# Six products in place of nine for the last tile's v and the v bias in a normalised window attention

### What does this kernel compute?

```
x: (B, T, N, C) = (4, 32, 98, 384) float32, H = 12 heads of hd = 32
def _gn(v):                       # 32 groups of 12 channels, over T and N of one batch
    g = v.reshape(B, T, N, 32, 12)
    return ((g - mean(g)) / sqrt(var(g) + 1e-5)).reshape(v.shape)
def _L0_conv_ref(x):              # attention over T inside each position n
    q, k, v = split(x @ w_qkv.T)
    attn = softmax(where(causal, -inf, q k^T * hd ** -0.5))
    return (attn v) @ w_proj.T + b_proj
return x + _L0_conv_ref(_gn(x))
```

### What does the change do?

The unit ("v", LAST, 0) gets a stationary operand of its own, `tail`, of four bands of 32 columns: the last tile's tokens hi, the same tokens lo, the mean hi, the mean lo. It is multiplied by w_hi and by w_lo, three chunks each: six matmuls. The bands of the result, rows 0-31, 32-63, 64-95 and 96-127, are partial sums: v is the sum of the first two, the bias the sum of the last two. ScalarE copies one band of each sum to SBUF (two copies in place of three, both to other partitions than they come from), VectorE adds the other band (two new instructions, ahead of its group 0), and the bias then stands in rows 96 to 127 of v_bias; three DMAs spread it. GpSimd makes `tail` in four instructions in place of two. The term x_lo·w_lo is now there too, which the three passes leave out.

```diff
-        xs = [sb(f"x_{s}", [P, KC, BIAS_N + OWN_TOKENS + FILL_N], F32R) for s in ("hi", "lo")]
+        xs = [sb(f"x_{s}", [P, KC, BIAS_N + OWN_TOKENS], F32R) for s in ("hi", "lo")]
+
+        tail = sb("tail", [P, KC, 4, T], F32R)
...
 # SyncE
-            sp.wait_ge(v_bias_kept, 1)
-            sp.dma_start(v_bias[0:T, :], v_bias[T:2 * T, :]).then_inc(v_bias_spread, 16)
+            sp.wait_ge(tail_added, 1)
+            for q in range(QUADS - 1):
+                sp.dma_start(v_bias[T * q:T * q + T, :], v_bias[P - T:P, :]).then_inc(v_bias_spread, 16)
...
 # TensorE, product(unit)
                     if before[0] == "y":
                         pe.wait_ge(y_added, added_count(before))
+                    elif before == ("v", LAST, 0):
+                        pe.wait_ge(tail_added, 2)
                     else:
...
                 if unit == ("v", LAST, 0):
 
-                    pe.wait_ge(fill_split, 1)
+                    pe.wait_ge(tail_step, 4)
+                    for wi in range(2):
+                        for k in range(KC):
+                            pe.wait_ge((w_hi, w_split)[wi], w_count(kind, k, 0))
+                            mm = pe.matmul(dst, tail[:, k, :, :].rearrange("p s n -> p (s n)"), ws[wi][:, 2, k, :],
+                                           start=wi + k == 0, stop=wi == 1 and k == KC - 1)
+                    mm.then_inc(acc_done, 1)
+                    return
...
 # ScalarE, keep(unit)
                     if i == LAST:
 
-                        for at in (slice(T, 2 * T), slice(2 * T, P)):
-                            a = act.copy(v_bias[at, :], src[at])
-                        a.then_inc(v_bias_kept, 1)
-                    else:
-
-                        wait(act, attended, i - 2)
+
+                        act.copy(v_bias[P - T:P, :], src[2 * T:3 * T]).then_inc(tail_copied, 1)
+                        a = act.copy(v_of(i)[0:T, :], src[T:2 * T])
+                        a.then_inc(tail_copied, 1)
+                        return
+                    wait(act, attended, i - 2)
...
 # VectorE, behind keep_bias of the prologue, ahead of group 0
+            terms = acc_of(("v", LAST, 0))[0]
+            dve.wait_ge(tail_copied, 1)
+            dve.tensor_tensor(v_bias[P - T:P, :], terms[P - T:P], v_bias[P - T:P, :], ALU.add).then_inc(tail_added, 1)
+            dve.wait_ge(tail_copied, 2)
+            dve.tensor_tensor(v_of(LAST)[0:T, :], terms[0:T], v_of(LAST)[0:T, :], ALU.add).then_inc(tail_added, 1)
...
 # GpSimd
-            fills = [e[:, :, BIAS_N + OWN_TOKENS:BIAS_N + OWN_TOKENS + FILL_N] for e in xs]
-            means = mean[:, :].unsqueeze(2).to_broadcast([P, KC, FILL_N])
+            means = mean[:, :].unsqueeze(2).to_broadcast([P, KC, T])
             pool.wait_ge(group_step, 1)
-            pool.tensor_copy(fills[0], means).then_inc(fill_hi, 1)
-            pool.wait_ge(fill_hi, 1)
-            pool.tensor_tensor(fills[1], means, fills[0], ALU.subtract).then_inc(fill_split, 1)
+            pool.tensor_copy(tail[:, :, 2, :], means).then_inc(tail_step, 1)
+            pool.wait_ge(tail_step, 1)
+            pool.tensor_tensor(tail[:, :, 3, :], means, tail[:, :, 2, :], ALU.subtract).then_inc(tail_step, 1)
+            pool.wait_ge(x_split, NB)
+            for s in range(2):
+                pool.tensor_copy(tail[:, :, s, :], xs[s][:, :, BIAS_N + OWN_TOKENS - T:BIAS_N + OWN_TOKENS]).then_inc(tail_step, 1)
...
-                    pool.wait_ge(v_bias_spread, 16)
+                    pool.wait_ge(v_bias_spread, 16 * (QUADS - 1))
                     bias_v(LAST)
```

More of the change, by code:

```diff
@@ L70 @@
 BIAS_N = 2
-FILL_N = P - T
 KINDS = "qkvp"
@@ L102 @@
 Y_ORDER = [u for u in ORDER if u[0] == "y"]
-KEPT_ORDER = [u for u in ORDER if u[0] != "y"]
+KEPT_ORDER = [u for u in ORDER if u[0] != "y" and u != ("v", LAST, 0)]
 LAST_HALF = BLOCK_N[-1] // 2
@@ L247, in windowed_norm_attention_kernel @@
         mean_split = sem("mean_split")
-        fill_hi = sem("fill_hi")
-        fill_split = sem("fill_split")
+        tail_step = sem("tail_step")
+        tail_copied = sem("tail_copied")
+        tail_added = sem("tail_added")
         bias_kept = sem("bias_kept")
-        v_bias_kept = sem("v_bias_kept")
         v_bias_spread = sem("v_bias_spread")
@@ L734, in bias_v @@
                 n = TILE[t][2]
-                pool.wait_ge(kept, kept_count(("v", t, 0)))
+                if t == LAST:
+                    pool.wait_ge(tail_added, 2)
+                else:
+                    pool.wait_ge(kept, kept_count(("v", t, 0)))
                 pool.tensor_tensor(v_of(t)[0:n, :], v_of(t)[0:n, :], v_bias[0:n, :], ALU.subtract).then_inc(v_biased, 1)
```

### Where does the old version spend its time?

One profiled execution on the slowest core, in us unless ns is written; L12 is line 12 of the kernel. 1 busy time (PEld: TensorE's weight loads), 2 busy tenths in 40 slices (PEclk: granted clock), 3 DMA queues, 4 the chain that ended last, 5 costly groups with the idle time before them and its releaser, 6 DMA issues.

```text
span 121.6 us, 3944 instructions; the slowest of 8 cores (120.5 to 121.6 us)
## 1 busy us (share of the span) xinstructions
PE 105.7 (87%) x1673; PEld 95.6 (79%) x1673; DVE 74.5 (61%) x162; ACT 58.6 (48%) x110; POOL 62.0 (51%) x68
## 2 busy tenths in 40 slices
PE   0010699999999999999999999999999999999990
PEld 0010358799989999888898889999999999887890
DVE  1066769488107920399165937982995699787542
ACT  4045699399553963347773533761741340320200
POOL 7859881500004970089349952990794289162000
PEclk9999999999999999999999999999999999999998
DMA  3999999950000000000000000000000000500464
GB/s 59 223 286 308 303 314 337 320 216 5 0 3 16 5 0 0 5 0 0 5 5 0 8 0 5 0 5 0 5 0 5 5 0 0 193 9 5 194 251 154
DMA packets 3521, 9.88 MB, mean 81 GB/s; under 512 B 528, under 2 KB 1456, under 8 KB 3504
## 3 DMA queue, kind: packets, MB, share of 16 engines
q1 hardware_dynamic: 3504, 9.64, 24.6%
HBM read 7.18 MB, written 2.41 MB: 79 GB/s over the span
## 4 chain that ended last, share of the span: by engine, by line
PE 85%; DMA 8%; DVE 2%; SPq 1%; POOL 0%; issue 0%; ACT 0%; DVEq 0%; ACTq 0%
PE acc L377 32%; PE acc L372 18%; PE acc L374 16%; DMA x_all<-in_x 8%; PE s_bank L391 6%; PE o_bank L410 6%; PE acc L419 5%; PE o_bank L338 2%; DVE raw L622 2%; SPq L306 1%; POOL rstd L772 0%; ACT w_hi L529 0%; DVE x_all L595 0%; DVE var L682 0%; DVEq L140 0%
## 5 line engine op out<-in xcount | busy, mean ns | idle before, releaser
L723 POOL TENSOR_TENSOR probs<-probs,peak 128x384 f32<-128x384 f32 (+1 forms) x13 | 10.8, 834 | 34.9 <-DVE peak L562 34.9
L730 POOL TENSOR_TENSOR p_pair<-probs,inv_pair 128x768 f32<-128x768 f32 (+1 forms) x13 | 19.3, 1483 | 2.2 <-DVE inv_pair L571 0.9
L560 DVE TENSOR_TENSOR probs<-s_bank,mask 128x384 f32<-128x384 f32 (+1 forms) x13 | 7.2, 552 | 21.0 <-PE s_bank L391 21.0
L377 PE MATMUL acc<-x_hi,w_hi 128*128 128x386 f32 (+3 forms) x72 | 17.1, 344 | 0.3 <-ACT w_hi L529 0.3
L377 PE MATMUL acc<-x_lo,w_hi 128*128 128x386 f32 (+3 forms) x72 | 16.9, 342 | 0.0
L377 PE MATMUL acc<-x_hi,w_lo 128*128 128x386 f32 (+3 forms) x72 | 16.9, 342 | 0.0
L485 ACT ACTIVATE k_pair<-acc,k_bias,parity 128x384 f32<-128x384 f32 (+2 forms) x24 | 14.7, 673 | 3.0 <-PE acc L377 2.7
L377 PEld LDWEIGHTS acc<-x_hi,w_hi 128*128 128x128 f32 x72 | 12.6, 189 | 1.2 <-issue 0.5
L377 PEld LDWEIGHTS acc<-x_lo,w_hi 128*128 128x128 f32 x72 | 12.7, 189 | 0.8
L377 PEld LDWEIGHTS acc<-x_hi,w_lo 128*128 128x128 f32 x72 | 12.6, 188 | 0.8
L736 POOL TENSOR_TENSOR x_all<-x_all,v_bias 128x384 f32<-128x384 f32 (+1 forms) x13 | 13.2, 1014 | 0.0
(11 more groups left out here) (80 smaller groups left out, 195.8 us busy)
## 6 DMA issues: line engine op xcount, KB each, us to landing
w_raw<-in_w SPq DMA_DIRECT2D x4, 576.0 KB, 14.6
x_all<-in_x SPq DMA_DIRECT2D x2, 576.0 KB, 6.6
out<-x_all SPq DMA_DIRECT2D x2, 576.0 KB, 3.8
x_all<-in_x SPq DMA_DIRECT2D x2, 512.0 KB, 11.5
x_all<-in_x SPq DMA_DIRECT2D x1, 768.0 KB, 9.6
x_all<-in_x SPq DMA_DIRECT2D x3, 256.0 KB, 12.4
out<-x_all SPq DMA_DIRECT2D x1, 768.0 KB, 3.5
x_all<-in_x SPq DMA_DIRECT2D x1, 432.0 KB, 10.5
```

Of the source, the lines that this page charges most:

```text
L377: mm = pe.matmul(dst, ws[wi][:, KINDS.index(kind), k, e * P:(e + 1) * P], xs[xi][:, k, last - n:last], **flags)
L723: pool.tensor_tensor(p, p, peak[0:n, t % 2, :].unsqueeze(2).to_broadcast([n, H, T]), ALU.subtract).then_inc(shifted, 1)
L730: pool.tensor_tensor(p_pair[t % 2][0:n], probs[t % 2][0:n].unsqueeze(2).to_broadcast([n, H, PAIR, T]), inv_pair[0:n, t % 2].unsqueeze(3).t ...
```

### How fast was the old version?

| | us |
|---|---|
| median of 3 runs (lowest, highest) | 123.48 (123.22, 123.98) |
| the profiled execution | 123.33 |
| its span, first to last instruction, slowest core | 121.6 |
| spans of the eight cores | 120.5 to 121.6 |

### What was expected?

The prediction took TensorE alone to bound the kernel from 23.86 us on. Three products fewer (-0.53) and 0.01 lost at the scores gave -0.52, a median of 122.95 us from 123.48, with a range of 122.5 to 123.7.

### What happened to the run time?

The kernel needs nearly the same time, 0.35% less.

The changed kernel takes 123.06 us in the median of 21 runs against 123.48 of 21 before; the ratio is 0.9965, 95% interval 0.9954 to 0.9977. That is 0.43 us less, between 0.28 and 0.57. Predicted were 122.95, or 0.53 less.

The account below looks back on a forecast made before the run.

Parts of the forecast that it names:

- The main term: TensorE, changed unit: six matmuls for nine, 1.05 us for 1.58, so 0.53 us less, at most 0.59.
- the 0.25 us: TensorE idle ahead of group 0's score loads; rival, chance 0.12: spent behind the wait for q, gain 0.27, median 123.2.
- the first of the prediction's three signs of being wrong: A wait on ScalarE showing ahead of the scores in the profile after.
- Mask of tile 0 "to about 0.1 us" where it was: VectorE, group 0: two additions ahead of the mask keep softmax where it is, 12.8 us behind the first k load.
- The 2.4 us of cover: Group 0: time to spare before TensorE wants the bank of block 1's first k unit, kept by ScalarE; cost 0.
- the 0.34 from which, by the prediction, they decide: GpSimd copies ahead of first products: from 0.34 us each they hold back w_lo; slower rival, chance 0.07, median 123.65.
- The sum: Whole kernel: -0.53 for three products fewer plus 0.01 lost at the scores, -0.52 in all, median called 122.95.
- with that wait everything moves forward with TensorE: Group 1: VectorE waits 7.22 us for TensorE's scores, GpSimd for VectorE's peaks, so all behind follows TensorE's gain; cost 0.
- Another of the prediction's own signs: The distance from the score loads of group 0 to those of group 1 growing would show the prediction wrong.

Follow-up runs that it names:

- the version with the old layout: Changed kernel with xs keeping 96 unused columns, every tensor at its old address, the tail's bands in a tensor not yet in use: 123.01 us, ratio 0.9964.

### Why was the prediction right, and where it missed?

**The main term held.** Three products fewer were put at 0.53 us; the unit went from 1.58 to 1.05, and the kernel with nine products of the tail lies 0.52 behind the one with six.

**The scores and q.** The prediction had TensorE and q arrive together, with 0.01 lost. The score loads begin at 10.94 us, just where it had them (34.80 - 23.86), and q allows 10.88, because a handover from ScalarE took 0.05 and not the 0.10 that I had read off one row. Nothing is lost here, and the 0.25 us doesn't lie behind the wait. Even so, the first of the prediction's three signs of being wrong shows in the rows, as the trace puts this 0.25 us on ScalarE; it held nothing back, so the sign was badly chosen.

**VectorE, SyncE and the cover.** Mask of tile 0 "to about 0.1 us" where it was: 12.72 against 12.80. Additions of 546 ns: 0.56 and 0.55. The 2.4 us of cover bore 1.8 us of delay without a trace, and 4.7 us cost 2.18. The three DMAs were issued in 1.80 us, and GpSimd took up the bias of the last tile 15.76 us behind the first k product, 15.87 before.

**GpSimd.** I took 0.2 us for a copy of 96 elements; they had 0.26, 0.26 and 0.33. The copies stayed below the 0.34 from which, by the prediction, they decide, and TensorE shows no gap. Part of this length may itself be waiting for w_lo, which these rows don't separate.

**What missed.** The sum said -0.52, the distances give -0.47 at the last matmul and the times -0.43 (-0.28 to -0.57). The times alone would allow the full -0.52, so the miss rests on the distances. The step that missed is the one that took TensorE's remaining work to be the same work at the same pace: "with that wait everything moves forward with TensorE". Another of the prediction's own signs showed it: the way from the scores of group 0 to those of group 1 grew, from 13.97 to 14.01 us. The narrower xs costs 0.10 us up to group 3. The prediction didn't count the shrinking of xs as an edit at all. Some hundredths come back behind group 3, and no experiment asks why.

**What stays open.** Why a narrower xs is read more slowly; it wasn't separated into stride and address. And what makes a packet of TensorE's instructions start late: that the place of the instructions in the queue decides is shown, and that TensorE stands for the packet, but the rule by which a packet is late isn't known. The one that I wrote down beforehand (247 more for nine fewer) was not put to the test.

### What carries over to other kernels?

Where the chain is one engine end to end, an instruction less there is worth its pace in the row, and the work lies in counting the cover of what stays behind: here 2.4 us for VectorE, 0.06 for q. Compare such small changes by distances inside each core, from an event behind the loads, as the start scatters by more than the gain. And when a kernel becomes slower after instructions were taken out of TensorE's queue, look for idle time that waits for nothing before blaming the work itself, and for an instruction packet that landed shortly before it ends; moving the queue by some instructions may give it back. Count in the trace how many instructions such an edit really adds.

### What did the hardware show that I had not expected?

- TensorE stood for 0.9 to 1.6 us on all eight cores in the middle of an attention, only because three products fewer stood ahead of it in its queue; 64 satisfied waits at the start of the queue, 32 instructions in the trace, removed this, 1.0079 to 0.9955. 247 of them (124 instructions) on the six-product kernel made up to 2.3 us of idle at another place.
- TensorE's instructions came in packets of 16 KB. The stands lie at places of its queue that are 256 or 512 instructions apart, and end 1.3 to 1.6 us behind the landing of a packet.
- A GpSimd subtraction and VectorE's scaling beside each other slowed both: 2.09 us for two of 0.83, 3.43 us for four steps that had 2.02.
- The same 54 matmuls of block 1 took 9.52 us with x in rows of 1570 elements, and with 1666 they took 9.50 in the version with the old layout and 9.49 before the change.
